# Attention scores as three products of rounded parts, split head by head, with GpSimd's order of work changed

**Profiler page.** How to read it: one execution, slowest core, us unless ns; L and a number is a source line. 1 busy time by engine, 2 the same in 40 slices (tenths; PEclk the granted TensorE clock), 3 DMA queues, 4 the chain that set the end, 5 groups by cost and what they waited for, 6 DMA issues and landing times. The chain is left out here.

```text
span 1168.9 us, 25261 instructions
## 1 busy us (share of the span) xinstructions
PE 1138.0 (97%) x6608; PEld 958.7 (82%) x6608; DVE 631.3 (54%) x1635; ACT 652.7 (56%) x1433; POOL 576.2 (49%) x663
## 2 busy tenths in 40 slices
PE   7988999999979999999999999999999999999998
PEld 5866788888858888888888888888888887888885
DVE  6299998888853343434444444344443444554555
ACT  4344555555557777777777777777777774000000
POOL 0178899889945555545555555545555551000000
PEclk9999999999989999999999999999999999999999
DMA  6555333442268888787879788887879763463421
GB/s 236 203 175 171 109 118 117 148 130 82 90 201 282 267 285 278 266 279 261 289 249 305 251 282 269 272 280 264 283 261 299 247 221 100 135 188 113 135 80 72
DMA packets 202167, 242.36 MB, mean 207 GB/s; under 512 B 18835, under 2 KB 166803, under 8 KB 200724
## 3 DMA queue, kind: packets, MB, share of 16 engines
q1 hardware_dynamic: 182162, 174.70, 46.9%
q0 software_dynamic: 18432, 67.12, 16.8%
q10 hardware_dynamic: 1538, 0.13, 0.1%
HBM read 202.04 MB, written 39.85 MB: 207 GB/s over the span
## 5 line engine op out<-in xcount | busy, mean ns | idle before, releaser
L861 DVE CUSTOM_DVE_ANT_0 prob<-scores,mask 128x544 f32<-128x544 f32 x256 | 185.5, 725 | 362.1 <-PE scores L708 356.6
L813 POOL TENSOR_SCALAR pn<-prob,rtotal 128x544 f32<-128x544 f32 x256 | 190.9, 746 | 232.1 <-DVE rtotal L869 201.1
L708 PE MATMUL scores<-k_raw,q_raw 128*128 128x288 f32 (+1 forms) x1024 | 279.9, 397 | 4.7 <-DVE top_s L861 2.6
L738 PE MATMUL outT<-pT,v_raw 128*128 128x128 f32 x2048 | 270.3, 275 | 0.0
L738 PEld LDWEIGHTS outT<-pT,v_raw 128*128 128x128 f32 x2048 | 248.8, 192 | 0.0
L769 ACT ACTIVATE prob<-prob,nbias,q_scale 128x544 f32<-128x544 f32 x256 | 215.3, 841 | 48.3 <-DVE nbias L873 44.4
L708 PEld LDWEIGHTS scores<-k_raw,q_raw 128*128 128x128 f32 x1024 | 181.8, 193 | 63.0 <-issue 32.1
L757 ACT COPY pT<-probsT 128x512 f32<-128x512 f32 x256 | 150.2, 587 | 113.8 <-PE probsT L719 103.4
L177 POOL DMA_INDIRECT v_raw<-in_v_c,row_now x128 | 140.3, 1096 | 38.4 <-issue 25.5
L477 POOL TENSOR_TENSOR o_raw<-o_raw,v_raw 128x256 f32<-128x256 f32 x160 | 142.3, 909 | 27.4 <-ACT o_raw L436 26.9
L719 PE MATMUL probsT<-ident,pn 128*128 128x128 f32 x1024 | 153.9, 273 | 0.0
(11 more groups left out here) (98 smaller groups left out, 1412.6 us busy)
## 6 DMA issues: line engine op xcount, KB each, us to landing
k_raw<-in_kT SPq DMA_DIRECT2D x512, 128.0 KB
kq_fresh<-o_raw SPq DMA_DIRECT2D x80, 256.0 KB, 2.3
q_raw<-kq_fresh SPq DMA_DIRECT2D x32, 512.0 KB, 4.5
heads_out<-o_out SPq DMA_DIRECT2D x32, 384.0 KB
o_raw<-heads_out SPq DMA_DIRECT2D x6, 2048.0 KB, 9.5
wo_raw<-in_w_all SPq DMA_DIRECT2D x11, 1024.0 KB, 5.5
k_raw<-kq_fresh SPq DMA_DIRECT2D x64, 128.0 KB
wo_raw<-in_woT SPq DMA_DIRECT2D x8, 1024.0 KB, 11.6
```

The lines of the kernel that those rows point to most:

```text
L708: mm = nc.tensor.matmul(out[:, at * PSIZE:(at + many) * PSIZE], q_raw[:, par, h * P:(h + 1) * P], k_raw[:, par, first + at:first + at + ma ...
L738: mm = nc.tensor.matmul(out, v_raw[:, par, c, hd], pT[:, w.slot(2), c * P:(c + 1) * P], start=(c == 0 and w.slot(GROUP) == 0), stop=False, ...
L813: nc.gpsimd.tensor_scalar(pn[:, v.slot(NS), :], prob[:, v.slot(NS), :], rtotal[:, v.slot(NS):v.slot(NS) + 1], 1.0, ALU.mult, ALU.mult).the ...
L861: nc.vector.tensor_tensor_reduce(prob[:, p4, :], scores(v.slot(2)), mask[:, places(h).start * S:places(h).start * S + KEYS], 1.0, -3e38, A ...
```

**Old kernel.**

| What | Value |
|---|---|
| Measured time, median of 3 | 1171.23 us |
| The profiled execution's own time | 1171.02 us |
| Its span | 1168.9 us |
| TensorE busy | 1138.0 us (97%) |
| VectorE busy | 631.3 us (54%) |
| ScalarE busy | 652.7 us (56%) |
| GpSimd busy | 576.2 us (49%) |
| Mean granted TensorE clock | 0.996 of full |
| First and last normalisation of the attention start at | 338.3 us and 976.3 us |
| 500 to 600 us: TensorE, VectorE, ScalarE, GpSimd busy | 100.0, 41.1, 74.9, 52.5 us |

**Computes.**

```python
q, k, v = x @ Wq.T, x @ Wk.T, x @ Wv.T          # B=32, S=32, 32 query heads, 8 key heads, D=128
q, k = rope(rmsnorm(q)), rope(rmsnorm(k))
kc, vc = k_cache[block_table], v_cache[block_table]        # 16 pages of 32 keys each
k_all, v_all = concat([kc, k]), concat([vc, v])            # 544 keys
scores = einsum('bqhd,bkhd->bhqk', q, repeat(k_all, 4)) / sqrt(128)
probs = softmax(where(valid, scores, -1e30))
o = einsum('bhqk,bkhd->bqhd', probs, repeat(v_all, 4))
x = x + o @ Wo.T
x = x + einsum('bct,bcd->bdt', x, weights[condition])
```

**Patch.** Queries and keys of the scores are split into a rounded part (`hi`, type fp32r) and the rest (`lo`), and the scores are the sum of hi*hi, hi*lo and lo*hi, in two halves of 272 keys. With `EVERY = 1` every head is split. GpSimd casts the keys of each unit (`k_hi`), VectorE subtracts (`k_lo`); ScalarE casts the queries of four units at once and VectorE subtracts them. GpSimd's step now does the normalisation of u-5, then the key cast of u, then the gathers (one unit later than before). VectorE's reciprocal is four units behind instead of three, TensorE's transposes four instead of three, its value products five instead of four. `prob` has eight buffers instead of four.

```diff
 TensorE
+                    if rounded(u):
+                        wait(pe, klo_done, splits(u, 1))
+                    if u.slot(GROUP) == 0:
+                        wait(pe, qlo_done, groups(u, 1))
                     wait(pe, max_done, u.n(-1))
+                        for half in range(2):
+                            ks = slice(half * HALF, (half + 1) * HALF)
+                            kh, kl = k_hi[:, part_slot(u), ks], k_lo[:, part_slot(u), ks]
+                            out = SP_[u.slot(2)][:, half, 0:HALF]
+                            nc.tensor.matmul(out, qh, kh, start=True, stop=False)
+                            nc.tensor.matmul(out, qh, kl, start=False, stop=False)
+                            mm = nc.tensor.matmul(out, ql, kh, start=False, stop=True)
-                v = u.back(3)
+                v = u.back(4)
                 if v.within(UNITS):
                     wait(pe, pn_done, v.n(1))
...
 GpSimd
             def step(u):
-                x = u.back(GATHER_LAG)
+                v = u.back(5)
+                if v.within(UNITS):
+                    waits(pool, pool_passed, [(rec_done, v.n(1)), (pt_done, v.n(-3))] + spent)
+                    nc.gpsimd.tensor_scalar(pn[:, v.slot(NPN), :], prob[:, v.slot(NS), :], rtotal[:, v.slot(NS):v.slot(NS) + 1], 1.0,
+                                            ALU.mult, ALU.mult).then_inc(pn_done, 1)
+                if u.within(UNITS) and rounded(u):
+                    landed = [(k_in[par], trips(u) * (16 * PLACES))] if h == EVERY - 1 else []
+                    waits(pool, pool_passed, landed + [(s_done, u.n(-2 * EVERY + 1))])
+                    nc.gpsimd.tensor_scalar(split_out(k_hi, u), head_keys(par, h), 1.0, 1.0, ALU.mult, ALU.mult).then_inc(khi_done, 1)
+                x = u.back(GATHER_LAG + 1)
...
-                v = u.back(4)
...
 VectorE
             def step(u):
+                if u.within(UNITS) and u.slot(GROUP) == 0:
+                    split_queries(u)
+                if u.within(UNITS) and rounded(u):
+                    par, h = (u.j // HK) % 2, u.j % HK
+                    wait(dve, khi_done, splits(u, 1))
+                    nc.vector.tensor_tensor(split_out(k_lo, u), head_keys(par, h), split_out(k_hi, u).bitcast(F32), ALU.subtract).then_inc(klo_done, 1)
                 v = u.back(2)
                 if v.within(UNITS):
...
-                    waits(dve, dve_passed, masked + [(s_done, v.n(1)), (pn_done, v.n(-3))])
-                    nc.vector.tensor_tensor_reduce(prob[:, p4, :], scores(v.slot(2)),
+                    waits(dve, dve_passed, masked + [(s_done, v.n(1)), (pn_done, v.n(-7))])
+                    nc.vector.tensor_tensor_reduce(halves(prob[:, p4, :]), scores(v),
...
-                w = u.back(3)
+                w = u.back(4)
                 if w.within(UNITS):
                     wait(dve, exp_done, w.n(1))
-                    wait(dve, pn_done, w.n(-3))
                     nc.vector.reciprocal(rtotal[:, p4:p4 + 1], total[:, p4:p4 + 1]).then_inc(rec_done, 1)
```

More of the change, by code:

```diff
@@ L38 @@
 GROUP = 4
+EVERY = 1
 TOK = B * S
@@ L588, in attend @@
     with s.ctx:
-        NS = 4
+        NS, NPN = 8, 4
         k_raw, v_raw, ident, q_scale = sh.k_raw, sh.v_raw, sh.ident, sh.q_scale
@@ L592, in attend @@
         v_fresh, q_raw = sh.v_fresh, sh.q_raw
+        k_hi = sb("k_hi", [P, 2, KEYS], F32R)
+        k_lo = sb("k_lo", [P, 2, KEYS], F32R)
+        q_hi = sb("q_hi", [P, 2, GROUP // EVERY, P], F32R)
+        q_lo = sb("q_lo", [P, 2, GROUP // EVERY, P], F32R)
         seq_f = sb("seq_f", [P, B])
@@ L595, in attend @@
         prob = sb("prob", [P, NS, KEYS])
-        pn = sb("pn", [P, NS, KEYS])
+        pn = sb("pn", [P, NPN, KEYS])
         top_s = sb("top_s", [P, NS])
@@ L613, in attend @@
         scale_moved, first_split = sem("scale_moved"), sem("first_split")
+        khi_done, klo_done, qhi_done, qlo_done = sem("khi_done"), sem("klo_done"), sem("qhi_done"), sem("qlo_done")
         s_done, mask_done, max_done, bias_done = sem("s_done"), sem("mask_done"), sem("max_done"), sem("bias_done")
@@ L643, in trips, with splits, rounded @@
             return u.per(TRIP, plus)
-        def places(h):
-            return slice(1 - h % 2, 1 - h % 2 + NPG)
+        def splits(u, plus=0):
+            return u.per(EVERY, plus)
+        def rounded(u):
+            return u.slot(EVERY) == EVERY - 1
         def places(h):
@@ L654, in attend, with scores, halves, part_slot @@
         AT = 512 - FIRST * PSIZE
-        def scores(i):
-            return SP_[i].rearrange("p a c -> p (a c)")[:, AT:AT + KEYS]
+        def scores(u):
+            if rounded(u):
+                return SP_[u.slot(2)][:, :, 0:HALF]
+            return SP_[u.slot(2)].rearrange("p a c -> p (a c)")[:, AT:AT + KEYS].rearrange("p (a c) -> p a c", a=2)
+        def halves(ap):
+            return ap.rearrange("p (a c) -> p a c", a=2)
+        def part_slot(u):
+            return (u.j // EVERY) % 2
+        def head_keys(par, h):
+            return k_raw[:, par, places(h), h * PSIZE:(h + 1) * PSIZE]
+        def split_out(buf, u):
+            return buf[:, part_slot(u), :].rearrange("p (n c) -> p n c", c=PSIZE)
+        def group_queries(par, h):
+            return q_raw[:, par, h * P:(h + GROUP) * P].rearrange("p (e c) -> p e c", c=P)[:, EVERY - 1:GROUP:EVERY, :]
         block = s.ctx.enter_context(nc.Block())
@@ L685, in _ @@
                     sp.wait_ge(sh.attn_in, ATTN_IN)
-                    wait(sp, s_done, before(1))
+                    wait(sp, qlo_done, before(GROUP))
+                    wait(sp, klo_done, before(EVERY))
+                    if EVERY > 1:
+                        wait(sp, s_done, before(1) - 1)
                     load_fresh(nc, sh, kq_f, par, b)
@@ L700, in step @@
                     par, h = (u.j // HK) % 2, u.j % HK
-                    if h == 0:
+                    if rounded(u):
+                        wait(pe, klo_done, splits(u, 1))
+                    elif h == 0:
                         wait(pe, k_in[par], trips(u) * (16 * PLACES))
-                        wait(pe, q_in[par], trips(u) * 16)
+                    if u.slot(GROUP) == 0:
+                        wait(pe, qlo_done, groups(u, 1))
                     wait(pe, max_done, u.n(-1))
[L705 to L709, removed]
+                    if rounded(u):
+                        qh, ql = (t[:, groups_slot(u), u.slot(GROUP) // EVERY, :] for t in (q_hi, q_lo))
+                        for half in range(2):
[5 more added lines that the diff above has]
+                            mm = nc.tensor.matmul(out, ql, kh, start=False, stop=True)
+                    else:
+                        first, cols = places(h).start, slice(h * PSIZE, (h + 1) * PSIZE)
+                        out = SP_[u.slot(2)].rearrange("p a c -> p (a c)")[:, AT:AT + KEYS]
+                        for at, many in ((0, FIRST), (FIRST, NPG - FIRST)):
+                            mm = nc.tensor.matmul(out[:, at * PSIZE:(at + many) * PSIZE], q_raw[:, par, h * P:(h + 1) * P],
+                                                  k_raw[:, par, first + at:first + at + many, cols], start=True, stop=True)
                     mm.then_inc(s_done, 1)
-                v = u.back(3)
+                v = u.back(4)
                 if v.within(UNITS):
@@ L718, in step @@
                     for c in range(4):
-                        tr = nc.tensor.transpose(TPa[:, c * P:(c + 1) * P], pn[:, v.slot(NS), at + c * P:at + (c + 1) * P], ident[:, :])
+                        tr = nc.tensor.transpose(TPa[:, c * P:(c + 1) * P], pn[:, v.slot(NPN), at + c * P:at + (c + 1) * P], ident[:, :])
                     tr.then_inc(pt_done, 1)
                     if v.slot(2) == 1:
-                        at = (v.slot(NS) - 1) * KEYS + CACHED
+                        at = (v.slot(NPN) - 1) * KEYS + CACHED
                         both = pn[:, :, :].rearrange("p u c -> p (u c)")[:, at:at + 2 * S]
                         nc.tensor.transpose(TPf[0:2 * S, 0:P], both, ident[:, :]).then_inc(ft_done, 1)
-                w = u.back(4)
+                w = u.back(5)
                 if w.within(UNITS):
@@ L746, in step, with round_queries @@
                                          start=False, stop=True, skip_group_check=True).then_inc(fpv_done, 1)
-            run(pe, step, 4)
+            run(pe, step, 5)
         @block.scalar
         def _(act):
+            def round_queries(g):
+                par, h = (g.j // HK) % 2, g.j % HK
+                if h == 0:
+                    wait(act, q_in[par], trips(g) * 16)
+                wait(act, s_done, g.n(-GROUP))
+                nc.scalar.copy(q_hi[:, groups_slot(g), :, :], group_queries(par, h)).then_inc(qhi_done, 1)
+            round_queries(Unit(0, 0))
             def step(u):
@@ L771, in step @@
                                          accum_out=total[:, u.slot(NS):u.slot(NS) + 1]).then_inc(exp_done, 1)
+                g = u.back(-GROUP)
```

(26 more changed lines are left out.)

**Predicted.** The prediction took a ring of GpSimd and VectorE, closing once per unit, as the bound: terms summed to 3.8 us, 3.65 taken, so 256 times 1.14 us, 292 us, on 1171 gave 1463, rounded to 1460 us, range 1390 to 1520.

**Outcome.** Run time went up by 17.5%.

The changed kernel takes 1377.03 us (median of 4 runs, 1374.11 to 1378.20), the kernel before 1171.28 us. The ratio is 1.175, 95% interval 1.173 to 1.177: 206 us slower.

What follows compares the result with a forecast made beforehand.

Steps and rivals of the forecast that it cites:

- ring of one unit: GpSimd and VectorE: reciprocal, normalisation, cast, subtraction, evacuation and next reciprocal close once per unit without overlap, taken as 3.65 us.
- TensorE's gain: TensorE's work per unit: expected to fall from 2.51 to about 2.3 us and to fit beside the ring.
- TensorE's busy share: Attention stage: TensorE was predicted to be busy about 62% of it.
- The clock: TensorE's clock: should it fall because TensorE is less busy, the time would be far above the range.
- The size of the ring: GpSimd and VectorE, per unit: terms summed to 3.8 us, 3.65 us taken, 1.14 us more in each of 256 units.
- second sum: The ring with the shortest normalisations (0.71 us) and subtractions of 0.65 us, given as nearer 3.5 us.
- from the start of the normalisation to that of the cast: GpSimd's step: normalisation 0.75 us, then some 0.15 us to the cast.
- from the start of the cast to that of the subtraction: GpSimd to VectorE: cast 0.75 us, as many elements as the normalisation, then a handoff of 0.2 us.
- Subtraction and evacuation: VectorE's step: two terms of the ring, 0.73 us each, the subtraction taken to be like the evacuation.
- The reciprocal and its handoff: VectorE to GpSimd: reciprocal behind the evacuation 0.16 us, from its end to the normalisation 0.29 us.
- mask and gaps: Last term of the ring's sum: mask and small gaps, 0.05 us per unit.
- The prediction's other side: Ring doesn't close, TensorE sets the pace: 0.19 us less in each of 256 units, 1122 us; faster had chance 0.05.

**Why the prediction was right in its direction and wrong in its size.**

The main cause is the order of work: the change makes one chain of GpSimd and VectorE that closes once per unit, and with the key cast put ahead of the normalisation, nothing else altered, the kernel took 1276.8 us instead of 1377.0. That is 100 of the 206 us; the other 106 us are taken up in the last point. A second cast per unit, whose result nobody reads, made the changed kernel 152 us longer, 0.60 us per unit for a spacing of 0.61 us: a term of the chain goes into the time in full, though GpSimd was busy for only 69 of 100 us.

- **What bounds it.** The prediction read from the diff that reciprocal, next normalisation, next cast, subtraction, evacuation and next reciprocal form a ring of one unit. This was right. VectorE rested 342 us before the subtraction of the keys until GpSimd's cast, GpSimd 241 us before the normalisation until VectorE's reciprocal.
- **TensorE's gain.** Its work was expected to fall from 2.51 to some 2.3 us a unit and to be hidden. Where TensorE doesn't wait, a unit's scores start 2.19 us after the last unit's in the changed kernel, and 2.35 us in the kernel before (units with the same products behind them):

```profile
612.79 1.08 PE L708 MATMUL scores<-k_raw,q_raw 128*128 128x288 f32 x4
...
615.14 1.08 PE L708 MATMUL scores<-k_raw,q_raw 128*128 128x288 f32 x4
```

```profile
619.72 0.37 PE L749 MATMUL scores<-k_hi,q_hi 128*128 128x272 f32 x1
...
621.91 0.37 PE L749 MATMUL scores<-k_hi,q_hi 128*128 128x272 f32 x1
```

  That is 0.16 us for the 0.19 forecast, and it is hidden: TensorE is no longer busy throughout. Moving the gathers one unit earlier took all of its 55.8 us of waits for values away and left the time at 1376.4 us. TensorE's busy share was put at 62% and is 81 of 100 us. The clock, named as what could take the time far above the range, was 0.979 on average, and the time is below the range.
- **The size of the ring: the step that failed.** The prediction summed 3.8 us, took 3.65, and came to 1460 us with a range from 1390. (Its second sum, with a normalisation of 0.71 and a subtraction of 0.65 us, was given as nearer 3.5, but these values make it 3.69, or 3.65 with the cast at 0.71 too.) Measured, the plain ring is 3.05 us. Two terms carry most of the error: from the start of the normalisation to that of the cast 0.75 + 0.15 = 0.90 us were put down, and it is 0.69; from the start of the cast to that of the subtraction 0.75 + 0.20 = 0.95, and it is 0.68. In this trace the recorded durations leave no room for a handoff: from 0.08 us ahead of the end of one record to 0.03 us behind it the next one starts, even on another engine. Only from the short reciprocal to the normalisation there are 0.23 us. Subtraction and evacuation were put at 0.73 each and space the starts by 0.64 and 0.65. The reciprocal and its handoff were 0.45 and are 0.39. Together that is 0.71 us too much in a ring of 3.05, and another 0.05 was added for mask and gaps.
- **What was missing.** A term of the other sign was left out: the queries' subtraction on VectorE, 512 columns every fourth unit, has no term in the prediction. It lies in VectorE's rest and still costs 29 us: narrowed to 4 columns, the kernel took 1347.7 us instead of 1377.0. While it runs, the normalisation beside it on GpSimd takes 1.21 us instead of 0.72. With this, and 3.88 us in the one unit in eight that makes the mask, the mean unit is 3.275 us.
- **The sum.** The mean unit grew from 2.502 to 3.275 us; 255 intervals of that are 197 us, and 6 more pass before the first normalisation. That is 203 of the 203.4 us by which the traces' spans differ.
- **Would the work have fitted in another order?** The prediction's other side, 1122 us, supposed an open ring and TensorE as the limit. With the ring open by the cast put first, the kernel took 1277 us, 106 more than before. There the keys' subtraction and the normalisation are released by the same cast and lie side by side, and the normalisation takes 1.24 us. With VectorE's pass over the same 544 columns reading one input from PSUM instead (the low part is then not computed), it fell to 0.78 us and the kernel to 1220 us. So 57 of those 106 us are this mutual exclusion, in which one engine's pass holds up the other's. With the same edit in the order of the change the kernel took 1372.8 us, only 4 less: the closed ring hid it. The last 49 us stay open. The trace shows there 40.8 us in which TensorE waits for gathered values, and 32 normalisations that still take 1.2 us beside the queries' subtraction; no run took either away.

The Trainium skill, page SBUF — State Buffer, section Who interferes with whom, says that a VectorE instruction with two SBUF inputs contends with a GpSimd instruction that reads SBUF, and that the later one stops until the first has finished. The changed kernel's trace agrees that one holds the other up: the normalisation takes 1.21 us beside the subtraction that started 0.07 us earlier, and ends 0.59 us after it; without it 0.72. On which of the two is held up, the records don't follow their starts: with the cast first, the normalisation's record starts 0.06 us ahead of the subtraction's and is still the one that grows, to 1.29 us.

**What to carry to other kernels.**

Where two engines feed each other, write down the order of each engine's step and count how many steps back every wait looks: a chain that comes back to itself one step later can set the unit, however idle both engines look, and swapping two lines can let it come back two steps later instead, which was worth 100 us here. Size such a chain by the spacing of starts in the trace, not by durations plus handoffs. Before moving work between VectorE and GpSimd, look what stands beside it on the other one: here VectorE's passes with two inputs from SBUF and GpSimd's normalisation held each other up, by some 0.5 us each time.

**What the runs showed of the hardware.**

- A gather's instruction on GpSimd took 1.10 us before the change (first row) and 1.55 us after it (second row), where nearly each gather starts 0.11 to 0.17 us after VectorE's subtraction of the keys. With one SBUF input in that pass it was 1.10 us again.

```profile
L177 POOL DMA_INDIRECT v_raw<-in_v_c,row_now x128 | 140.3, 1096 | 38.4 <-issue 25.5
```

```profile
L178 POOL DMA_INDIRECT v_raw<-in_v_c,row_now x128 | 198.5, 1551 | 35.3 <-issue 18.6
```

  The Trainium skill, page SBUF — State Buffer, section Who interferes with whom, infers that such a two-input pass leaves the generation of descriptors alone, as it takes only the read side; here the measurement differs, by 0.45 us a gather. Which of the gather's accesses is stopped wasn't tried.
- TensorE's granted clock fell for a few microseconds after some of its rests. Windows of the changed kernel (columns: TensorE, its weight loads, VectorE, ScalarE, GpSimd, clock, DMA share, GB/s):

```profile
613.00:616.00 3.00, 1.34 (x12) 1.08 (x11) 1.60 (x5) 2.27 (x7) 1.29 (x3) 0.99 0.55 195
616.00:618.00 2.00, 2.00 (x11) 2.00 (x10) 1.62 (x6) 0.51 (x2) 0.42 (x2) 0.50 0.50 199
618.00:620.00 2.00, 2.00 (x14) 2.00 (x13) 0.77 (x2) 1.28 (x3) 1.84 (x3) 0.66 0.39 78
620.00:622.00 2.00, 2.00 (x20) 2.00 (x19) 1.45 (x5) 0.93 (x4) 1.95 (x2) 1.00 0.97 357
```

  In the first stretch TensorE waited 1.66 us for gathered values; in the second it was granted 0.50, the lower level of 1.2 GHz, and score products started 0.22 to 0.23 us apart instead of 0.12 to 0.13. The ring didn't notice: the normalisations there started 3.03 us apart. Between 350 and 1180 us of the changed kernel TensorE rested 25 times for 1.6 us or more, waiting for gathered values; the clock fell to 0.50 nine times, each time during or just behind such a rest, and 16 such rests brought no fall. With the gathers earlier, which took these rests away, the clock didn't fall in that stretch; its mean rose from 0.979 to 0.990 and the time stayed.
